# A fused eight-sequence network on one core: the late layers as two interleaved streams of half the tokens

## The chip, the core and the metric

The kernel runs on one core of a Trainium2 chip, as one program. A core has a matrix engine (TensorE, PE in the rows; its weight loads are listed apart as PEld), VectorE (DVE), ScalarE (ACT), GpSimd (POOL) and SyncE (SP), which here only issues transfers. Each engine works through its own queue of instructions in order, and the engines hold each other up by semaphores alone. All work is in float32. The metric is the device time of one execution in microseconds (us).

## The reference, cut to what matters

```python
def reference(...):                       # x: 8 sequences x 1024 tokens x 256 channels, float32
    x = x + 0.5 * ffn(layernorm(x))       # silu(x Wg^T) * (x Wu^T), then Wd^T; 768 hidden
    x = x + delta(layernorm(x))           # 16 heads, keys of 64, values of 128
    x = x + 0.5 * ffn(layernorm(x))       # from here on: the late layers
    x = x + 0.5 * shift_ffn(layernorm(x))
    x = x + block_attention(layernorm(x)) # 16 heads of 16, blocks of 64 tokens, rotary, causal
    x = x + 0.5 * shift_ffn(layernorm(x))

# delta: causal convolution of 4 taps and silu on q, k, v; q and k normalised; per token
S = a_t * (S - b_t * k_t (k_t S)) + k_t v_t
o_t = S q_t                               # then a root-mean-square norm and Wo

# shift_ffn: xp is x one token earlier
r = sigmoid((mu_r * x + (1 - mu_r) * xp) Wr^T)
k = (mu_k * x + (1 - mu_k) * xp) Wk^T
out = r * (relu(k)^2 Wv^T)
```

## The kernel before

The 8 sequences are handled one after the other, each in 2 **groups** of 512 tokens: 16 groups, four to a pass of a hardware loop. A group goes through the first feed-forward layer, through projections and convolution, and then through the **recurrence** of the delta layer: 8 **chunks** of 64 tokens (`CHUNKS`), in which the per-token rule is solved for 64 tokens at once.

The steps of chunk c on TensorE (`recurrence`, from L2081): `old_state` (keys times the state), `from_state` and `output` of the chunk before, `output_t` of the chunk before that (behind `normal_out`, a wait for VectorE's `normalise`), `solve` (behind VectorE's `right_side`), `new_state` (behind ScalarE's copy of the solution), and `keys_t` of the next chunk. VectorE (from L952) does `right_side`, `s_update`, `keys`, `mean_square` and `normalise`; ScalarE (from L1460) copies the solution, squares the output and copies transposed outputs; GpSimd (from L1199) computes the root for `normalise`, and in chunks 0 to 2 solves the second half of the chunks' small triangular systems, column by column (`substitute`, columns 1 to 30). Its result goes through memory by SyncE's transfers (`spill`, `scatter`, L407 to L417) and is needed on TensorE in chunk 3 (the wait for `d_back`).

The **late layers** of one group (`tail` on each engine: second feed-forward layer, token shift "s", block attention, token shift "u") are run in the recurrence of the *next* group. `tail` is a generator on each engine; `next(rest)`, through `fill(n)`, emits one piece of it. `FILL_FIRST = 10` pieces come ahead of chunk 0. Then the table `FILL` says how many pieces go to three places of each chunk: on TensorE behind `old_state`, behind `solve` and `output`, and behind `keys_t`; on VectorE the first two lie between `right_side` and `s_update`, the third behind `keys` and `mean_square` and ahead of `normalise` of the chunk before. Behind the last group the late layers run alone, with nothing between them.

```python
FILL = [(2, 2, 2)] * 5 + [(1, 1, 1)] * 3 + [(0, 0, 0)]
```

The pieces have names by half of the group (0 or 1, 256 tokens each): `x0s` the transposes of half 0 for the shift "s", `x0a` those for attention, `x0u` those for "u"; `q00` a query and key product; `sc00` to `sc03` scores, `pt00` to `pt03` transposed weights and `av00` to `av03` weighted values of half 0; `oa0`, `ao0` the output's transposes and product. Half 1's attention starts when half 0's is done. TensorE writes each into one of three PSUM banks, in turns, in the fixed order of `tail_ring`; `claim` (L1630) waits until the engine that read the bank's last content has freed it. Further waits of TensorE named below: `transposed` (L1636) for the normalised tokens, `weighted` for the transposed weights (L1708), `normal_out` (L2068) for VectorE's normalised output. On VectorE `mix` makes the shift's two inputs, `rotate` the rotary products, `soft` masks the scores and subtracts the maximum, `sums` adds the exponents that ScalarE made, `scaled` divides the weighted values, `values` adds the shift's result. On GpSimd `rstd` is a layer norm's root and `masked_keys` spreads the keys over heads.

## Time and profile before

| | |
|---|---|
| time before, median of 3 runs | 7938.85 us (7925.99 to 7946.14) |
| the profiled execution's own time | 7923.61 us |
| its span | 7921.5 us |
| mean granted clock of TensorE, as a share of full speed | 0.901 |
| TensorE busy | 6393.1 us, 81% of the span |
| VectorE busy | 4580.4 us, 58% |
| ScalarE, GpSimd busy | 2614.0 us, 33%; 2274.8 us, 29% |

The span is the stretch from the first to the last instruction in the trace of one execution. Busy times of the engines lie beside each other, so they don't add up to the span. The granted clock is the share of TensorE's full speed in a stretch: its two levels are 1.2 and 2.4 GHz, so 0.5 would be the lower one throughout. A row of a timeline has the start, the length, the engine, the line, the operation with its tiles, and in brackets how long the engine was idle before it and what ended that.

### The profile page before, as it was taken

Reading aid. Unit: us, or ns where it says so; the run is one execution under the profiler, and the core shown is the slowest. Engines: PE = TensorE matmul, PEld = TensorE weight load, DVE = VectorE, ACT = ScalarE, POOL = GpSimd, SP = SyncE. Lnnn points to the kernel's source line nnn. Section 1 sums busy time; section 2 is a strip of 40 time slices with the busy share of each in tenths; the row PEclk is TensorE's granted clock in tenths of the full one; section 3 lists DMA queues with packets and bytes.
Section 4 is the critical chain, followed back from the end, with each engine's and each line's share of the span. In section 5 each row is a group of like instructions: output and inputs, shape, how many; then the busy total and the mean of one; then the engine's idle time right before and its main releaser. Section 6 shows DMA issues by size and latency. Waiting matters only on the chain. (4 is left out here: it accounts for less than half of the span.)

```text
span 7921.5 us, 162593 instructions
## 1 busy us (share of the span) xinstructions
PE 6393.1 (81%) x60192; PEld 4617.5 (58%) x60192; DVE 4580.4 (58%) x9651; ACT 2614.0 (33%) x5275; POOL 2274.8 (29%) x3893
## 2 busy tenths in 40 slices
PE   7787887877878788787878878788787887878776
PEld 4565656656565565655656566565655656556564
DVE  6556564655656546565565746557565465755653
ACT  3224242332424224242242423324242252423321
POOL 2414223141321413224142331413214132241321
PEclk9898898989989898898988989899898998989898
DMA  1100001001010110001100110011001100111000
GB/s 52 28 36 21 26 30 36 28 21 38 25 28 28 27 43 21 22 32 27 39 21 26 31 34 28 21 38 31 22 28 27 43 21 22 33 25 39 21 27 3
DMA packets 376536, 226.37 MB, mean 29 GB/s; under 512 B 336896, under 2 KB 353920, under 8 KB 367488
## 3 DMA queue, kind: packets, MB, share of 16 engines
q1 hardware_dynamic: 375680, 215.29, 9.4%
q8 instruction: 496, 8.13, 0.4%
q14 instruction: 360, 2.95, 0.1%
HBM read 156.54 MB, written 58.72 MB: 27 GB/s over the span
## 5 line engine op out<-in xcount | busy, mean ns | idle before, releaser
L1562 PE MATMUL PS<-BIG 32*32 32x32 f32 (+3 forms) x23744 | 1095.7, 258 | 330.4 <-PEq L1708 194.8
L800 DVE SCALAR_TENSOR_TENSOR PS<-BIG,CW,PS 128x512 f32<-128x512 f32 x1536 | 1155.9, 753 | 203.5 <-DVEq L798 125.2
L1562 PEld LDWEIGHTS PS<-BIG 64*64 64x64 f32 (+2 forms) x23744 | 913.9, 135 | 514.5 <-issue 500.4
L1562 PE MATMUL PS<-XT,BIG 128*128 128x512 f32 x2048 | 1048.3, 644 | 49.7 <-PEq L1885 49.7
L1565 PE MATMUL PS<-CST,BIG 128*128 128x128 f32 x3536 | 602.2, 312 | 536.2 <-PEq L1638 209.8
L1565 PEld LDWEIGHTS PS<-CST,BIG 128*128 128x128 f32 x3536 | 447.1, 158 | 684.4 <-issue 668.8
L1062 POOL TENSOR_TENSOR RSTD<-VAR,NHALF 128x2 f32<-128x2 f32 x202 | 141.9, 702 | 1981.7 <-POOLq L1061 1981.7
L1562 PEld LDWEIGHTS PS<-XT,BIG 128*128 128x128 f32 x2048 | 390.4, 202 | 386.1 <-issue 377.5
L1562 PE MATMUL PS<-BIG,CST 128*128 128x256 f32 (+1 forms) x1360 | 499.3, 512 | 102.0 <-PEq L1955 95.6
L1223 POOL TENSOR_TENSOR FR<-MS,NHALF 128x8 f32<-128x8 f32 x128 | 209.9, 1640 | 1249.6 <-POOLq L1222 982.2
L1145 POOL TENSOR_TENSOR BIG<-BIG 128x30 f32<-128x30 f32 (+14 forms) x960 | 517.2, 539 | 136.4
L1142 POOL TENSOR_TENSOR BIG<-BIG 128x30 f32<-128x30 f32 (+14 forms) x960 | 474.1, 494 | 177.2 <-POOLq L1206 53.8
L1562 PE MATMUL PS<-XT,WG 128*128 128x256 f32 (+1 forms) x1200 | 450.1, 502 | 44.6 <-PEq L1632 25.2
L1562 PE MATMUL PS<-BIG,VO 128*128 128x256 f32 x2080 | 466.6, 382 | 0.9 <-PEq L2203 0.9
L1562 PEld LDWEIGHTS PS<-CST,BIG 64*64 64x64 f32 (+1 forms) x4224 | 347.2, 180 | 192.4 <-issue 191.6
L1562 PEld LDWEIGHTS PS<-BIG,CST 128*128 128x128 f32 x1360 | 263.3, 205 | 308.6 <-issue 282.6
L1562 PEld LDWEIGHTS PS<-BIG,VO 128*128 128x128 f32 x2080 | 395.8, 191 | 62.3 <-issue 8.9
L1562 PE MATMUL PS<-XT,WU 128*128 128x256 f32 (+1 forms) x1200 | 410.1, 466 | 0.0
L1562 PE MATMUL PS<-CST,BIG 64*64 64x64 f32 (+1 forms) x4224 | 354.3, 250 | 32.2 <-PEq L1852 19.9
L1562 PE MATMUL PS<-S,KQ 64*64 64x128 f32 x8192 | 366.2, 328 | 13.6 <-PEq L2100 13.4
L1397 ACT ACTIVATE BIG<-PS 128x512 f32<-128x512 f32 x512 | 303.9, 594 | 211.5 <-ACTq L1396 211.3
L1562 PE MATMUL PS<-WD,BIG 128*128 128x256 f32 x1584 | 352.5, 381 | 21.6 <-PEq L1606 18.2
(148 smaller groups left out, 9994.9 us busy)
## 6 DMA issues: line engine op xcount, KB each, us to landing
BIG<-in_wv SPq DMA_DIRECT2D x16, 2048.0 KB, 7.5
BIG<-in_wo SPq DMA_DIRECT2D x16, 2048.0 KB, 7.5
BIG<-in_wq SPq DMA_DIRECT2D x16, 1024.0 KB, 4.9
BIG<-in_wk SPq DMA_DIRECT2D x16, 1024.0 KB, 7.5
cells_in<-BIG SPq DMA_DIRECT2D x128, 128.0 KB, 2.7
BIG<-cells_in SPq DMA_DIRECT2D x32, 512.0 KB, 3.7
cells_out<-BIG SPq DMA_DIRECT2D x32, 512.0 KB, 3.2
cells_nat<-BIG SPq DMA_DIRECT2D x32, 512.0 KB, 4.1
```

The source lines that it names most:

```text
L800: op = v.scalar_tensor_tensor(y, pre[:, j:j + G], CW[:, i * TAPS + j:i * TAPS + j + 1], y, ALU.mult, ALU.add)
L1062: q.tensor_tensor(out=RSTD[:, 2 * k:2 * k + 2], in0=VAR[:, 2 * k:2 * k + 2], in1=NHALF[:, 0:2], op=ALU.pow).then_inc(rstd_ready, 1)
L1142: q.tensor_tensor(out=tmp, in0=each(cells[:, 0:j, j], j, w), in1=over(cells[:, j, j + 1:SUB], j, w), op=ALU.mult)
L1145: q.tensor_tensor(out=cells[:, 0:j, j + 1:SUB], in0=cells[:, 0:j, j + 1:SUB], in1=tmp, op=ALU.add)
L1223: q.tensor_tensor(out=FR[:, :], in0=MS[:, :], in1=NHALF[:, :], op=ALU.pow).then_inc(fr_ready, 1)
L1397: a.activation(TH[:, (i % 2) * G:(i % 2) * G + G], conv_bank(i), ACT.Tanh, scale=0.5).then_inc(cth_ready, 1)
L1562: return nc.tensor.matmul(out_, l, r, start=start, stop=stop)
L1565: return nc.tensor.matmul(out_, in_, ident, is_transpose=True, start=True, stop=True)
```

## The change

The late layers of the two halves become two generators of their own, `late(0)` and `late(1)`, of 20 steps each. `SLOTS` numbers 24 slots, three to a chunk, and `LATE_AT` says in which slots each stream takes a step: half 0 in slots 1 to 20, half 1 in slot 3 and then in slots 5 to 23. So half 1 follows half 0 by two slots at first and three after, and the two attentions overlap. On TensorE a slot has two parts, half 0's step and half 1's, and a chunk now has six places: behind `old_state` (half 0), in front of `solve` (half 1), behind `solve` and `output` (half 0), in front of `new_state` (half 1), behind `new_state` (half 0) and behind `keys_t` (half 1). On the other engines a slot's steps of both halves stand next to each other, at the same three places of a chunk as before, but with one slot at each place in all chunks. The order of the PSUM ring follows the slots. Scores, weights, masked keys, values and output get buffers for each half, laid into memory that was free at that time; the transposed tokens `XT` are kept by halves, and `mix` of half 0 copies one more column pair.

```diff
 HG = G // 2
 SC_W = 12300
 FILL_FIRST = 10
-FILL = [(2, 2, 2)] * 5 + [(1, 1, 1)] * 3 + [(0, 0, 0)]
+FILL = [(1, 1, 1)] * CHUNKS + [(0, 0, 0)]
+SLOTS = 3 * CHUNKS
+LATE_AT = ((*range(1, 21),), (3, *range(5, 24)))
...
+def late_steps(h):
+
+    names = {0: [f"x{h}s"], 1: [f"k{h}s", f"r{h}s"], 2: [f"v{h}s"], 3: [f"x{h}a"], 4: [f"q{h}0", f"q{h}1", f"va{h}"]}
+    names.update({5: [f"vd{h}0", f"vd{h}1"], 6: [f"kt{h}0", f"kt{h}1"], 7: [f"sc{h}0"], 8: [f"sc{h}1"]})
+    for i in range(5):
+        names[9 + i] = ([f"av{h}{i - 1}"] if i else []) + ([f"pt{h}{i}"] if i < 4 else []) + ([f"sc{h}{i + 2}"] if i < 2 else [])
+    names.update({14: [f"oa{h}"], 15: [f"ao{h}"], 16: [f"x{h}u"], 18: [f"k{h}u", f"r{h}u"], 19: [f"v{h}u"]})
+    return names
+
+
 def tail_ring():
 
     order = ["x0f", "x1f"]
-    order += [f"g0{m}" for m in range(HT)]
-    for m in range(HT):
-        order += [f"g1{m}"] + {0: ["d0"], 4: ["x0s"]}.get(m, [])
-    order += ["k0s", "r0s", "d1", "v0s", "x1s", "k1s", "r1s", "x0a", "q00", "q01", "v1s", "va0", "vd00", "vd01", "x1a"]
-    for h in range(2):
-        if h == 1:
-            order += ["q10", "q11", "va1", "x0u", "vd10", "vd11"]
-        order += [f"kt{h}0", f"kt{h}1", f"sc{h}0", f"sc{h}1"]
-        for i in range(4):
-            order += [f"pt{h}{i}"] + ([f"sc{h}{i + 2}"] if i < 2 else []) + [f"av{h}{i}"]
-        order += [f"oa{h}", f"ao{h}"]
-    order += ["k0u", "r0u", "v0u", "x1u", "k1u", "r1u", "v1u"]
+    order += [f"g0{m}" for m in range(HT)] + ["g10", "d0", "g11", "g12", "g13"]
+    for n in range(SLOTS):
+        order += {0: ["g14", "g15"], 1: ["d1"]}.get(n, [])
+        for h in range(2):
+            if n in LATE_AT[h]:
+                order += late_steps(h).get(LATE_AT[h].index(n), [])
     return {name: i % 3 for i, name in enumerate(order)}, order
...
+                    xt = XTH[:, :, h, :]
                     if h == 0:
                         v.tensor_copy(xt[:, :, 0], prev)
+                        v.tensor_copy(XTH[:, :, 1, 0], xt[:, :, HG])
                         dve.drain()
                     else:
-                        v.tensor_copy(prev, xt[:, :, G])
-                    old = xt[:, :, HG * h:HG * h + HG]
-                    v.tensor_tensor(out=v3(XD, KT), in0=xt[:, :, HG * h + 1:HG * h + HG + 1], in1=old, op=ALU.subtract)
+                        v.tensor_copy(prev, xt[:, :, HG])
+                    old = xt[:, :, 0:HG]
+                    v.tensor_tensor(out=v3(XD, KT), in0=xt[:, :, 1:HG + 1], in1=old, op=ALU.subtract)
...
+
+                def late(h):
+
+                    mix(h, 0)
+                    yield
+                    yield
+                    yield
+                    yield
+                    values(h, 0)
+                    yield
+                    normal(h, x, TXN, txn_ready)
+                    yield
+                    yield
+                    yield
+                    rotate(h, 0)
+                    rotate(h, 1)
+                    yield
+                    yield
+                    spread(h, 0)
+                    spread(h, 1)
+                    yield
+                    yield
+                    yield
+                    yield
+                    soft(h, 0)
+                    yield
+                    yield
+                    soft(h, 1)
+                    sums(h, 0)
+                    yield
+                    yield
+                    soft(h, 2)
+                    sums(h, 1)
+                    yield
+                    yield
+                    scaled(h, 0)
+                    soft(h, 3)
+                    sums(h, 2)
+                    yield
+                    yield
+                    scaled(h, 1)
+                    sums(h, 3)
+                    yield
+                    yield
+                    scaled(h, 2)
+                    yield
+                    yield
+                    scaled(h, 3)
+                    yield
+                    yield
+                    yield
+                    yield
+                    ps, free = ring(f"ao{h}")
+                    dve.wait_ge(ao_ps, 1)
+                    dve.sem_inc(ao_ps, -1)
+                    v.tensor_tensor(out=half(x, h), in0=half(x, h), in1=ps, op=ALU.add).then_inc(free, 1)
+                    dve.drain()
+                    stats(h, x)
+                    yield
+                    normal(h, x, TXN, txn_ready)
+                    yield
+                    mix(h, 1)
+                    yield
+                    yield
+                    yield
+                    yield
+                    yield
+                    yield
+                    values(h, 1)
+                    yield
...
+                streams = late(0), late(1)
+                for n in range(SLOTS):
+                    if n == 0:
+                        hidden(1, 4)
+                        hidden(1, 5)
+                    if n == 1:
+                        down(1)
+                    now = [streams[h] for h in range(2) if n in LATE_AT[h]]
+                    for s in now:
+                        next(s)
+                    if n == 2:
+                        normal(1, x, TXN, txn_ready)
+                    for s in now:
+                        next(s)
+                    yield
...
+                def late(h):
+
+                    yield
+                    yield
+                    rstd(h)
+                    yield
+                    yield
+                    rotated()
+                    yield
+                    yield
+                    pool.wait_ge(qkt_ready, 1)
+                    pool.sem_inc(qkt_ready, -1)
+                    masked_keys(h, 0)
+                    masked_keys(h, 1)
+                    yield
+                    yield
+                    masked_keys(h, 2)
+                    yield
+                    masked_keys(h, 3)
+                    yield
+                    pool.wait_ge(km_used[h], 1)
+                    pool.sem_inc(km_used[h], -1)
+                    yield
+                    yield
+                    yield
...
+                streams = late(0), late(1)
+                for n in range(SLOTS):
+                    if n == 1:
+                        rstd(1)
+                    for h in range(2):
+                        if n in LATE_AT[h]:
+                            next(streams[h])
+                    yield
...
+                streams = late(0), late(1)
+                for n in range(SLOTS):
+                    if n == 0:
+                        gate_up(1, 4)
+                        gate_up(1, 5)
+                    if n == 1:
+                        down(1)
+                    for h in range(2):
+                        if n in LATE_AT[h]:
+                            next(streams[h])
+                        if n == SLOTS - 1 and h == 1:
+                            for free in ring_free:
+                                pe.wait_ge(free, 1)
+                                pe.sem_inc(free, -1)
+                        yield
...
                     if c >= 1:
                         from_state(c - 1)
                         output(c - 1, 0)
+                    fill(1)
...
                         output(c - 1, 1)
                     if c == CHUNKS - 1:
                         break
-                    fill(FILL[c][1])
+                    fill(1)
                     if c == 3:
                         copied()
                         inverse_q(1, 1, bank(2))
                     if c >= 5:
                         copied()
                         projected(c - 5)
+                    fill(1)
                     new_state(c)
+                    fill(1)
                     if c in (2, 4):
                         copied()
                     if c == 3:
...
                     if c >= 5:
                         added()
                     keys_t(c + 1)
-                    fill(FILL[c][2])
+                    fill(1)
                     if c == 3:
                         pe.wait_ge(kh_ready, 1)
                         pe.sem_inc(kh_ready, -1)
                         inverse_t(1, 0, bank(2))
                 last = CHUNKS - 1
                 new_state(last)
-                fill(FILL[last][1])
+                fill(2)
                 copied()
                 projected(last - 5)
                 normal_out()
                 from_state(last)
                 output(last, 0)
                 output(last, 1)
-                fill(FILL[last][2])
+                fill(2)
                 added()
                 output_t(last - 1, 0)
...
```

The first listing is of VectorE, between chunks 5 and 6 of the recurrence. `S<-S,CE,PS` is the state's update, `BIG<-PS,DCR` the keys, `MS` the mean square, and the rows that wait for `fr_ready` are `normalise`. Before:

```order
L916 SCALAR_TENSOR_TENSOR S<-S,CE,PS 128x128 [waits snew_ps]
L916 SCALAR_TENSOR_TENSOR S<-S,CE,PS 128x128 x3
L916 SCALAR_TENSOR_TENSOR S<-S,CE,PS 128x128 [waits snew_ps]
L916 SCALAR_TENSOR_TENSOR S<-S,CE,PS 128x128 x3
L924 TENSOR_TENSOR BIG<-PS,DCR 128x512 [waits ktr_ps]
L931 TENSOR_REDUCE MS<-BIG 128x4 [waits sqo_ready] x2
L935 SCALAR_TENSOR_TENSOR MS<-MS,ST 128x8
L905 TENSOR_TENSOR BIG<-PS,FR 128x512 [waits fr_ready]
L905 TENSOR_TENSOR BIG<-PS,FR 128x512
```

After:

```order
L943 SCALAR_TENSOR_TENSOR S<-S,CE,PS 128x128 [waits snew_ps]
L943 SCALAR_TENSOR_TENSOR S<-S,CE,PS 128x128 x3
L951 TENSOR_TENSOR BIG<-PS,DCR 128x512 [waits ktr_ps]
L958 TENSOR_REDUCE MS<-BIG 128x4 [waits sqo_ready] x2
L962 SCALAR_TENSOR_TENSOR MS<-MS,ST 128x8
L582 COPY XT<-PREV 128x2 [waits txs_ready]
L583 COPY XT<-XT 128x2
L588 TENSOR_TENSOR BIG<-XT 128x512
L592 SCALAR_TENSOR_TENSOR BIG<-BIG,MU,XT 128x256 x4
L662 TENSOR_TENSOR BIG<-PS,NBR 128x128 [waits av_ps]
L932 TENSOR_TENSOR BIG<-PS,FR 128x512 [waits fr_ready]
L932 TENSOR_TENSOR BIG<-PS,FR 128x512
```

Half 0's second `mix` (`XT`, `MU`) and the last `scaled` of half 1 (`BIG<-PS,NBR`) now stand between the mean square and `normalise`.

The second is of TensorE at the same place: `CST,KQ` is `keys_t`, `S,KQ` of 64x128 is `old_state`, and the row that waits for `on_ready` is `output_t` behind `normal_out`. Before:

```order
L1562 MATMUL PS<-CST,KQ 64x64 [waits wo_free]
L1562 MATMUL PS<-CST,KQ 64x64 x7
L1562 MATMUL PS<-CST,KQ 64x64 [waits ktr_even]
L1562 MATMUL PS<-CST,KQ 64x64 x7
L1565 MATMUL PS<-CST,BIG 128x128 [waits ring_free1,ob_ready]
L1565 MATMUL PS<-CST,BIG 128x128 x3
L1562 MATMUL PS<-S,KQ 64x128 [waits s_ready]
L1562 MATMUL PS<-S,KQ 64x128 x15
L1562 MATMUL PS<-WOUT,BIG 128x256 [waits kh_ready,oat_ready,ring_free2]
L1562 MATMUL PS<-WOUT,BIG 128x256 x3
L1565 MATMUL PS<-CST,BIG 128x128 [waits on_ready]
```

After:

```order
L1583 MATMUL PS<-CST,KQ 64x64 [waits wo_free]
L1583 MATMUL PS<-CST,KQ 64x64 x7
L1583 MATMUL PS<-CST,KQ 64x64 [waits ktr_even]
L1583 MATMUL PS<-CST,KQ 64x64 x7
L1583 MATMUL PS<-BIG 64x32 [waits ring_free0,pt_ready]
L1583 MATMUL PS<-BIG 64x32 x7
L1583 MATMUL PS<-S,KQ 64x128 [waits s_ready]
L1583 MATMUL PS<-S,KQ 64x128 x15
L1586 MATMUL PS<-CST,BIG 128x128 [waits kh_ready,on_ready]
L1586 MATMUL PS<-CST,BIG 128x128 x3
L1583 MATMUL PS<-S,KQ 64x128 x16
```

The output's transposes (waiting for `ob_ready`) and its product `ao` (`WOUT`) are gone from this place, and a weighting of half 1 (`BIG 64x32`) stands there; the transposes of `x0u` have moved in front of `keys_t`, where they don't show here.

The third is of GpSimd in chunk 2: rows of `BIG<-BIG` are the substitution, and `BIG<-BIG,CST` are masked keys. Before:

```order
L1145 TENSOR_TENSOR BIG<-BIG 128x20x11
L1223 TENSOR_TENSOR FR<-MS,NHALF 128x8 [waits ms_ready]
L1081 TENSOR_TENSOR BIG<-BIG,CST 128x256 [waits qkt_ready]
L1081 TENSOR_TENSOR BIG<-BIG,CST 128x256 x3
L1081 TENSOR_TENSOR BIG<-BIG,CST 128x256 [waits km_used]
L1081 TENSOR_TENSOR BIG<-BIG,CST 128x256
L1142 TENSOR_TENSOR BIG<-BIG 128x210
L1145 TENSOR_TENSOR BIG<-BIG 128x21x10
```

After:

```order
L1168 TENSOR_TENSOR BIG<-BIG 128x210
L1171 TENSOR_TENSOR BIG<-BIG 128x21x10
L1168 TENSOR_TENSOR BIG<-BIG 128x198
L1171 TENSOR_TENSOR BIG<-BIG 128x22x9
L1168 TENSOR_TENSOR BIG<-BIG 128x184
L1171 TENSOR_TENSOR BIG<-BIG 128x23x8
L1168 TENSOR_TENSOR BIG<-BIG 128x168
L1171 TENSOR_TENSOR BIG<-BIG 128x24x7
L1168 TENSOR_TENSOR BIG<-BIG 128x150
L1171 TENSOR_TENSOR BIG<-BIG 128x25x6
L1108 TENSOR_TENSOR BIG<-BIG,CST 128x256 [waits qkt_ready]
L1108 TENSOR_TENSOR BIG<-BIG,CST 128x256 x3
```

Half 0's first masked keys have moved from in front of column 21 of the substitution to behind column 25.

## Rows read from the trace of the kernel before

**Rows 1.** Stretches of one group's recurrence: length, then busy us (instructions) by engine, PEclk.
```profile
4123.57:4368.48 244.91, 189.23 (x2482) 155.67 (x2482) 130.93 (x331) 57.61 (x100) 63.51 (x87) 0.89 0.09 27
4123.57:4224.73 101.16, 71.63 (x825) 57.55 (x824) 56.42 (x135) 19.98 (x35) 43.21 (x67) 0.82 0.07 18
4224.73:4368.48 143.75, 117.60 (x1657) 98.11 (x1658) 74.50 (x198) 37.62 (x65) 20.30 (x20) 0.93 0.10 33
4154.33:4192.31 37.98, 26.13 (x280) 21.17 (x282) 20.29 (x48) 5.79 (x10) 16.38 (x22) 0.77 0.00 1
4309.51:4335.76 26.25, 22.23 (x260) 18.90 (x260) 12.90 (x39) 5.79 (x10) 2.33 (x2) 1.00 0.01 2
```

**Rows 2.** Waits of TensorE, same group: us in total, times, longest.
```profile
PE PS L1565 <- PEq L1638: 12.5, 4, 5.3
PE PS L1562 <- PEq L1632: 11.6, 4, 7.4
```

**Rows 3.** Timeline of TensorE between chunks 5 and 6: start, length, [idle before].
```profile
4304.45 1.10 PE L1562 MATMUL PS<-S,KQ 64*64 64x128 f32 x32 [0.57 <-PEq L2100]
4305.48 1.99 PE L1562 MATMUL PS<-WOUT,BIG 128*128 128x256 f32 x8
4309.73 0.63 PE L1565 MATMUL PS<-CST,BIG 128*128 128x128 f32 x4 [2.26 <-PEq L2069]
```

**Rows 4.** The late layers alone, behind the last group, columns as in 1.
```profile
7772.00:7921.50 149.50, 87.31 (x565) 63.23 (x564) 62.52 (x136) 25.27 (x42) 18.06 (x25) 0.81 0.01 4
```

**Rows 5.** Waits of TensorE in that stretch.
```profile
PE PS L1562 <- PEq L1632: 24.4, 10, 5.2
PE PS L1562 <- PEq L1708: 15.0, 8, 3.7
```

**Rows 6.** Timeline, two mixes and a shift.
```profile
4130.82 1.67 DVE L580 SCALAR_TENSOR_TENSOR BIG<-BIG,MU,XT 128x256 f32<-128x256 f32 x4
...
4158.56 2.69 DVE L580 SCALAR_TENSOR_TENSOR BIG<-BIG,MU,XT 128x256 f32<-128x256 f32 x4
...
4161.55 0.76 PE L1562 MATMUL PS<-BIG,WKR 128*128 128x256 f32 x1 [7.38 <-PEq L1632]
```

**Rows 7.** Timeline of VectorE between chunks 5 and 6.
```profile
4302.15 2.16 DVE L916 SCALAR_TENSOR_TENSOR S<-S,CE,PS 128x128 f32<-128x128 f32 x8 [0.61 <-DVEq L913]
4304.22 0.68 DVE L924 TENSOR_TENSOR BIG<-PS,DCR 128x512 f32<-128x512 f32 x1
...
4306.17 0.17 DVE L935 SCALAR_TENSOR_TENSOR MS<-MS,ST 128x8 f32<-128x8 f32 x1
4308.30 1.29 DVE L905 TENSOR_TENSOR BIG<-PS,FR 128x512 f32<-128x512 f32 x2 [1.96 <-DVEq L904]
```

**Rows 8.** Timeline of GpSimd in chunk 2, first and last of ten.
```profile
4199.05 1.02 POOL L1142 TENSOR_TENSOR BIG<-BIG 128x210 f32<-128x210 f32 x1
...
4205.98 0.49 POOL L1145 TENSOR_TENSOR BIG<-BIG 128x150 f32<-128x150 f32 x1
```

**Rows 9.** Timeline of SyncE's queue behind the substitution.
```profile
4215.59 0.34 SPq L407 DMA_DIRECT2D cells_out<-BIG  x1
...
4222.34 1.38 SPq L417 DMA_DIRECT2D BIG<-cells_nat  x2
```

**Rows 10.** DMA issues: KB each, median us to landing.
```profile
BIG<-cells_nat SPq DMA_DIRECT2D x64, 128.0 KB, 3.7
```

**Rows 11.** Timeline of ScalarE, one exponent.
```profile
4202.21 0.63 ACT L1315 ACTIVATE BIG<-BIG 128x512 f32<-128x512 f32 x1 [1.82 <-ACTq L1314]
```

**Rows 12.** VectorE by line, same group: busy, mean ns of one.
```profile
L630 DVE TENSOR_TENSOR BIG<-BIG,AMX 128x512 f32<-128x512 f32 x8 | 6.9, 861 | 0.6
L628 DVE TENSOR_REDUCE AMX<-BIG 128x8 f32<-128x512 f32 x8 | 5.5, 686 | 0.7
L626 DVE TENSOR_TENSOR BIG<-PS,CST 128x512 f32<-128x512 f32 x8 | 5.5, 686 | 11.7 <-DVEq L625 11.7
...
L590 DVE SCALAR_TENSOR_TENSOR XB<-BIG,XB 128x512 f32<-128x512 f32 x4 | 3.2, 810 | 0.4
```

364 lines of the change are left out of this document (114 added, 250 removed).

## The prediction

> **What bounds the kernel now.** First the table by stretches: one group's recurrence, with the previous group's late layers between its steps, lasts 244.91 us, and TensorE works for 189.23 of them [rows 1]. No other engine comes near: VectorE has 130.93, ScalarE 57.61, GpSimd 63.51. So 55.7 us a group are TensorE's waits, and the mean clock of 0.89 adds time, since matmuls at the lower level (1.2 instead of 2.4 GHz) take twice as long. The first three chunks wait 101.16 - 71.63 = 29.5 us at 0.82, the last five 26.2 us at 0.93. Chunk 1 is worst (11.9 us at 0.77), chunk 6 best (4.0 us at 1.00).
>
> Then TensorE's waits by line [rows 2]: the normalised tokens of a transposition (`transposed`), and a PSUM bank or mixed tokens in `claim` and `shift`, together 24.1 us, the longest 7.4. Both belong to the late layers; the recurrence's own normalised output is another, shorter one [rows 3]. A late step is issued some microseconds after its producer was asked for; what counts is how much other work of TensorE lies between.
>
> Behind the last group the late layers run alone: 149.50 us with 87.31 of TensorE at 0.81 [rows 4], and of its waits 24.4 us are again for a bank or mixed tokens and 15.0 for attention's transposed weights (`weighted`) [rows 5].
>
> **The change part by part.** No matmul is added or removed; VectorE gets one 128x2 copy more for each mix of half 0, a column pair against the four 128x256 operations of the mix itself (I count it as nothing; at worst it is part of the hand-overs below). What moves is the order. I walked one group in the new order with the trace's durations at the full clock, engine by engine, and wrote down each wait of TensorE.
>
> *Chunks 0 to 2.* Half 0's mix is followed at once by its `shift`, which waits 4.2 (mix 1.67 alone, 2.69 beside GpSimd [rows 6], with subtraction, copy and hand-over, less the new state in front); the two old waits for a mix were like it, the worst 7.38 [rows 6]. I add 0.9 for the first FFN. In chunk 1 half 0's transposes wait 4.4 (3.5 to 5.2) because VectorE does half 1's mix and then the normalisation; half 1's `shift` waits 4.2 for the bank of `q00`, freed by a rotation that stands behind state update, keys and mean square: from 4302.15 to 4306.34 in a like place, 4.2 [rows 7]. In chunk 2 the scores need masked keys, and GpSimd now does columns 21 to 25 of the substitution first: from 4199.05 to 4206.47, 7.4 us [rows 8]. The transposes, new state and keys in front hide the rest, 4.8 remain, and 0.4 elsewhere. Sum 0.9 + 4.2 + 4.4 + 4.2 + 4.8 + 0.4 = 18.9 against 29.5 today.
>
> *Chunk 3.* The substitution on GpSimd ends when it did, and the trip through memory behind it keeps its length: from 4215.59 to 4222.34 + 1.38 + 3.7 for the landing, 11.8 us [rows 9, 10]. TensorE arrives earlier, so part of what was won becomes a wait there: 4.4. Half 1's first score now waits for the bank of half 0's `av00`, scaled behind keys and mean square, from 4304.22 to 4306.34 [rows 7], 2.1 and with scaling and hand-over 3.0. The inverse's last copy stands on ScalarE behind two exponents (0.63 each [rows 11]), whose scores VectorE treats one after the other (0.69 + 0.69 + 0.86 [rows 12]): 4.5. The normalised output 2.4, small ones 0.4. Sum 14.7.
>
> *Chunks 4 and 5.* The output's copy behind an exponent: 2.24 + 0.63 = 2.9. The bank of `av03`, scaled behind state update, keys and mean square: 4.2 and hand-over, 4.3. Small ones 0.3; in chunk 5 3.9, mostly the normalised output. Sum 11.4.
>
> *Chunks 6 and 7.* Here the order listings show it. Today VectorE updates the state at 4302.15 and normalises at 4308.30, of which 1.96 us are idle, waiting for GpSimd's root [rows 7]; TensorE has `ao` in front (1.99) and waits 0.57 and 2.26 [rows 3]. After, VectorE does half 0's second mix (2.7) and a scaling (0.3) inside that pause: 3.0 - 1.96 = 1.0 later. TensorE has a weighting there (0.7, as long as the transposes beside it) in place of `ao`, and x0u's transposes in place of `oa`'s: 0.57 + 2.26 + 1.0 + 1.99 - 0.7 = 5.1, and 5.3 with the hand-over to the mix. One chunk later the values' 1.5 (0.69 + 0.81, [rows 12]) and the other mix (2.6) stand there, 4.1 in place of 3.0: 1.1 more, of which half 0's last value products on TensorE take back 0.9: 5.5. With small ones of 1.5, and 6.2 in the group's end where half 1's last steps run alone: 18.5.
>
> *Sum.* 18.9 + 14.7 + 11.4 + 18.5 = 63.5 at the full clock. The same walk through the old order gives 66 where the trace has 55.7: waits shrink when matmuls in front run at half clock, and the chains on the other engines don't. I scale alike: 63.5 x 55.7 / 66 = 53.6, so -2.1 a group, -34 us over 16 groups. Bounds: nothing scaled, +7.8 a group; half of the 26.1 us of waits in chunks 3 to 5 hidden as well, 13 more won.
>
> *The last group's late layers.* Two streams fill each other's waits. The attention of one half has 7.5 of the 15.0 us at `weighted` [rows 5] and as much again in front of its scores, banks and output, 15; half 1's vanish between half 0's matmuls (-15), and of 24.4 us at `claim` and `shift` [rows 5] I take half, -13. That is -28, to 121; at best half of today's 62 us of waits goes (-31), at worst nothing.
>
> *Total.* -34 - 28 = -62. In the profiled execution (7923.61 of its own, span 7921.5) that is 7862; the median of the runs is 15 above it, so 7938.85 - 62 = **7877 us**.
>
> **A rule that speaks against it.** The clock's rows first: chunk 1, with the wait of 7.38, was granted 0.77, and chunk 6, whose waits sum to 4.0, was granted 1.00 [rows 1, 6]. My sum leaves the clock alone. It has nine waits of 4.2 to 5.5, spread over seven chunks; today the longest at two lines are 5.3 and 7.4 [rows 2]. The Trainium skill (TensorE: Matmul & The Clock Gate, "HAM oscillation — how this bites in real kernels") says that a wait between bursts of matmuls throttles TensorE again, so that each burst starts cold and the cost is paid at every wait. By that rule several middling waits cost more than one long one, and the result would be the first rival below; today's chunks 1 and 6 agree with it as far as they go.
>
> **The rivals.**
> - *The clock falls in chunks 3 to 7 (slower).* New waits of 4.3 to 5.5 stand where today the clock is 0.93. If it falls to the 0.82 of the first chunks, 0.11 x 143.75 us at a busy share of 0.82 are 12.9 a group, +207, in all 8084; half of that fall gives 7981. Middle 8030. It decides from (62 + 24) / 16 = 5.4 us a group, a clock below 0.88. Against it: waits shared among chunks, none above 5.5.
> - *VectorE's queue (slower).* Late work stands in front of `normalise`; a piece whose input is late delays the recurrence itself. If nothing of the waits is covered, idle time is 63.5: +7.8 x 16 - 28 = +97, 8036. It makes the kernel slower than measurable from 3.3 us a group. For it: 2.69 against 1.67 for a mix beside GpSimd [rows 6].
> - *More is won.* The 7.38 wait is gone and chunks 0 to 2 go from 0.82 to 0.90: 0.08 x 71.63 = 5.7 a group, -92: 7785. With the return from memory hidden too (4.4) 7715.
> - *Nothing comes of it.* TensorE's waits move from the front chunks to 3 to 7 and the lone layers win little: 7915 to 7960.
>
> **How the numbers follow.** The forecast (7820 to 7915) 0.30, more won 0.22, nothing 0.18, the clock 0.17, VectorE's queue 0.13. Under 0.3% (24 us) a measurement here can't tell a change from none. Faster 0.30 + 0.22 = 0.52, same 0.18, slower 0.17 + 0.13 = 0.30. The range goes from 7700 (all of "more won", 0.08 below) to 8060 (between the clock's two prices, 0.08 above).
>
> **What would show it.** Right: idle time of chunks 0 to 2 near 19 to 20 us; a wait of 4 us or more for the return from memory in chunk 3 that was not there; waits for the normalised output of some 5 us in front of chunks 6 and 7; the lone late layers near 121 us; clocks as before by chunk. Wrong: chunks 3 to 7 below 0.88; the waits for PSUM banks longer than 4.5, since both streams share three banks in one fixed order, which I could only walk through; or VectorE idle in front of `normalise`, with a late step as the cause.

## The result, and the profile after

The changed kernel takes 8004.58 us (median of 4 runs, 7997.82 to 8016.46) against 7932.42 us of the kernel before in the same runs: a ratio of 1.0091, with a 95% interval of 1.0073 to 1.0108. It is 72 us slower, where 62 us faster was forecast.

The first view is again the table by stretches, of the ninth group of the changed kernel: the whole recurrence, chunks 0 to 2, chunks 3 to 7, and chunks 1 and 6 alone (columns as in [rows 1]).

```profile
4164.90:4415.71 250.81, 195.57 (x2481) 160.32 (x2481) 130.69 (x333) 57.27 (x100) 61.25 (x87) 0.87 0.08 25
4164.90:4254.62 89.72, 69.46 (x745) 53.32 (x744) 48.41 (x122) 16.56 (x29) 41.56 (x66) 0.89 0.04 13
4254.62:4415.71 161.09, 126.11 (x1736) 106.99 (x1737) 82.28 (x213) 40.71 (x71) 19.69 (x23) 0.86 0.11 31
4190.96:4223.17 32.21, 24.63 (x241) 18.12 (x242) 17.88 (x44) 5.79 (x10) 17.39 (x24) 0.84 0.00 1
4348.73:4383.82 35.09, 27.17 (x272) 22.84 (x272) 13.93 (x41) 6.28 (x11) 2.33 (x2) 0.89 0.00 1
```

Beside [rows 1] the first three chunks have gone from 101.16 to 89.72 us, with less idle time (20.3 for 29.5) and a clock of 0.89 for 0.82. The last five have gone from 143.75 to 161.09 us: 35.0 us idle for 26.2, and 0.86 for 0.93. Idle time of the whole is as it was (55.2 for 55.7); TensorE is busy for 195.57 us in place of 189.23 with the same matmuls, because more of them run at the lower clock.

The waits of TensorE in the same group, in the columns of [rows 2]: L2078 is `normal_out`, L1714 the scores (masked keys, or the bank), L1655 and L1661 are what L1632 and L1638 were.

```profile
PE PS L1586 <- PEq L2078: 18.8, 5, 6.2
PE PS L1583 <- PEq L1714: 12.9, 4, 4.6
PE PS L1583 <- PEq L1655: 9.2, 4, 4.6
PE PS L1586 <- PEq L1661: 3.6, 2, 3.4
```

The waits of the late layers at `transposed` and `claim` have shrunk, from 24.1 to 12.8 us. `normal_out`, the recurrence's own wait, is now the largest. How that comes is seen between chunks 5 and 6, on VectorE and on TensorE, as in [rows 7] and [rows 3].

```profile
4339.90 2.15 DVE L943 SCALAR_TENSOR_TENSOR S<-S,CE,PS 128x128 f32<-128x128 f32 x8 [0.35 <-DVEq L940]
...
4343.92 0.17 DVE L962 SCALAR_TENSOR_TENSOR MS<-MS,ST 128x8 f32<-128x8 f32 x1
...
4345.40 1.67 DVE L592 SCALAR_TENSOR_TENSOR BIG<-BIG,MU,XT 128x256 f32<-128x256 f32 x4
4346.99 0.28 DVE L662 TENSOR_TENSOR BIG<-PS,NBR 128x128 f32<-128x128 f32 x1
4347.52 1.29 DVE L932 TENSOR_TENSOR BIG<-PS,FR 128x512 f32<-128x512 f32 x2 [0.25 <-DVEq L931]
```

```profile
4342.31 1.10 PE L1583 MATMUL PS<-S,KQ 64*64 64x128 f32 x32
4348.96 1.08 PE L1586 MATMUL PS<-CST,BIG 128*128 128x128 f32 x4 [5.54 <-PEq L2078]
```

The chain on VectorE, from the state's update to `normalise`, is 7.62 us long where it was 6.15: the mix fills the pause that was there, and adds 1.5. But TensorE, with nothing of weight behind `old_state`, waits 5.54 us for it, where it had `ao` to do and waited 2.26. 

The late layers alone, behind the last group, from the same step on as [rows 4]:

```profile
7861.60:7997.60 136.00, 88.43 (x568) 64.30 (x568) 61.99 (x138) 25.75 (x43) 18.44 (x25) 0.81 0.01 5
```

They take 136.00 us in place of 149.50: 13.5 us won, at the same clock.

A sum over many groups makes the rest comparable. For each kernel below, over the first 15 groups: mean length of the recurrence with the group's end behind it; TensorE's idle time in it (pauses of at least 0.15 us); **half-clock work**, which is the time at the lower clock less the idle time inside it, so that half of it is lost; and the **falls** of the clock to its lower level. Length less idle time less half of the half-clock work is 170 to 172 us in each kernel; it is 176 where matmuls were added.

| kernel | time, us | against before (95%) | length | idle | half-clock work | falls |
|---|---|---|---|---|---|---|
| before | 7932.42 | | 247.3 | 57.4 | 37.1 | 8.3 |
| changed | 8004.58 | 1.0091 (1.0073 to 1.0108) | 252.1 | 55.8 | 50.9 | 10.9 |
| normalise first | 7988.34 | 1.0056 (1.0038 to 1.0074) | 249.0 | 52.6 | 51.0 | 10.7 |
| before, two delays | 8011.63 | 1.0093 (1.0073 to 1.0112) | 251.9 | 60.1 | 41.4 | 9.1 |
| before, one longer wait | 7972.31 | 1.0054 (1.0038 to 1.0071) | 249.3 | 59.9 | 36.4 | 8.1 |
| half 1 ahead, both places | 7840.43 | 0.9879 (0.9860 to 0.9899) | 242.1 | 49.6 | 44.4 | 8.6 |
| half 1 ahead of solve's place | 7862.46 | 0.9918 (0.9898 to 0.9937) | 242.8 | 50.9 | 42.6 | 8.7 |
| before, pieces at solve | 8067.51 | 1.0175 (1.0158 to 1.0192) | 255.0 | 61.8 | 42.7 | 9.0 |
| scalings early | 8010.66 | 1.0094 (1.0074 to 1.0115) | 251.1 | 56.0 | 47.4 | 10.3 |
| scalings and inverse | 7953.22 | 1.0025 (1.0013 to 1.0037) | 247.5 | 53.9 | 43.7 | 9.6 |
| busy in the wait | 7999.95 | 1.0090 (1.0073 to 1.0107) | 249.7 | 49.9 | 47.2 | 9.7 |
| combined | 7703.56 | 0.9711 (0.9695 to 0.9727) | 232.5 | 46.1 | 29.8 | 7.2 |
| combined, last chunk covered | 7631.73 | 0.9632 (0.9612 to 0.9652) | 229.0 | 45.6 | 23.8 | 6.1 |
| the same, columns early | 7637.55 | 0.9634 (0.9618 to 0.9650) | 229.0 | 43.0 | 30.4 | 7.3 |

So the difference is: 16 x (55.8 - 57.4) = -26 of idle time, 16 x (50.9 - 37.1) / 2 = +110 of half-clock work, -13.5 of the lone layers, -7 of TensorE's other time in the recurrence and +13 between the recurrences. That makes 76, as far as the two profiled executions lie apart (spans of 7997.6 and 7921.5 us); the medians differ by 72.

By stretch, as means of the same 15 groups: chunks 0 to 2 got 13.0 us shorter (idle time from 30.3 to 20.3, half-clock work from 20.4 to 14.8), chunks 3 to 5 got 8.7 us longer (17.5 to 21.8, and 11.9 to 26.0), chunks 6 and 7 got 9.0 us longer (9.6 to 13.7, and 5.0 to 10.1). Most of the added half-clock work lies in chunks 3 to 5, between waits for scores, for the inverse and for copies.

### The profile page after: what moved, and what is told of

Its sections match the earlier page's. It is cut to its first block and busy times, and to the rows that moved or that the text cites. A ratio compares the mean times of both kernels' runs of the same rounds, so it can differ in the third digit from the quotient of the medians.

```text
span 7997.6 us, 162627 instructions
## 1 busy us (share of the span) xinstructions
PE 6506.3 (81%) x60192; PEld 4689.5 (59%) x60192; DVE 4580.8 (57%) x9685; ACT 2609.9 (33%) x5275; POOL 2239.0 (28%) x3893
## 5 line engine op out<-in xcount | busy, mean ns | idle before, releaser
L827 DVE SCALAR_TENSOR_TENSOR PS<-BIG,CW,PS 128x512 f32<-128x512 f32 x1536 | 1156.2, 754 | 195.3 <-DVEq L825 117.1
L1583 PE MATMUL PS<-BIG 64*64 64x128 f32 (+3 forms) x23200 | 1096.4, 261 | 198.6 <-PEq L1714 85.6
L1583 PEld LDWEIGHTS PS<-BIG 64*64 64x64 f32 (+2 forms) x23200 | 933.6, 140 | 351.6 <-issue 335.8
L1586 PE MATMUL PS<-CST,BIG 128*128 128x128 f32 x3536 | 594.8, 309 | 548.0 <-PEq L2078 299.7
L1583 PE MATMUL PS<-BIG,CST 128*128 128x256 f32 (+1 forms) x1360 | 516.2, 525 | 108.6 <-PEq L1964 97.6
L1171 POOL TENSOR_TENSOR BIG<-BIG 128x30 f32<-128x30 f32 (+14 forms) x960 | 492.9, 513 | 136.4
L1168 POOL TENSOR_TENSOR BIG<-BIG 128x30 f32<-128x30 f32 (+14 forms) x960 | 467.6, 487 | 185.4 <-POOLq L1232 55.5
L1583 PEld LDWEIGHTS PS<-CST,BIG 64*64 64x64 f32 (+1 forms) x4224 | 326.4, 165 | 186.4 <-issue 185.6
L1583 PE MATMUL PS<-S,KQ 64*64 64x128 f32 x8192 | 394.4, 339 | 0.0
L943 DVE SCALAR_TENSOR_TENSOR S<-S,CE,PS 128x128 f32<-128x128 f32 x1024 | 275.7, 341 | 205.1 <-DVEq L940 205.1
L1583 PE MATMUL PS<-WD,BIG 128*128 128x256 f32 x1584 | 353.8, 381 | 24.8 <-PEq L1629 18.5
```

What stands on the lines that cost most here:

```text
L827: op = v.scalar_tensor_tensor(y, pre[:, j:j + G], CW[:, i * TAPS + j:i * TAPS + j + 1], y, ALU.mult, ALU.add)
L943: i = v.scalar_tensor_tensor(S[:, new + m * DV:new + m * DV + DV], S[:, old + m * DV:old + m * DV + DV], CE[:, decay_at(c, m):decay_at(c, ...
L1168: q.tensor_tensor(out=tmp, in0=each(cells[:, 0:j, j], j, w), in1=over(cells[:, j, j + 1:SUB], j, w), op=ALU.mult)
L1171: q.tensor_tensor(out=cells[:, 0:j, j + 1:SUB], in0=cells[:, 0:j, j + 1:SUB], in1=tmp, op=ALU.add)
L1583: return nc.tensor.matmul(out_, l, r, start=start, stop=stop)
L1586: return nc.tensor.matmul(out_, in_, ident, is_transpose=True, start=True, stop=True)
```

## The experiments

**Two delays in the kernel before.** Does a wait of that length cost more than itself? The kernel before gets VectorE work in front of `normalise`, and nothing else.

```diff
                     fill(FILL[c][2])
+                    if c in (5, 6):
+                        for _ in range(4):
+                            v.tensor_reduce(AMX[:, :], v3(S[:, 0:512], HB), AX, ALU.add)
+                            dve.drain()
                     if c >= 1:
                         normalise(c - 1, 0)
```

> The kernel before, with four added reductions of 128x512 (2.8 us, result unused) on VectorE ahead of normalise at the ends of chunks 5 and 6, and nothing else changed. The waits for the normalised output there, 2.3 and 1.7 us, should become about 5 and 4.5, as in the changed kernel: +5.6 us of idle time a group. Theory A: the clock of chunk 6, 1.00 before, falls, with 5 to 10 us more of half-clock time in chunks 6 and 7: +2.5 to 5 more a group, in all +130 to +170: 8060 to 8100. Theory B (idle time alone): +90, 8020.

It took 73 us more than the kernel before (8011.63 against 7938.64). TensorE's wait at `normal_out` over the run, in the kernel before (L2069) and with the delays (L2073):

```profile
PE PS L1565 <- PEq L2069: 97.9, 48, 2.3
```

```profile
PE PS L1569 <- PEq L2073: 151.0, 48, 3.7
```

Idle time grew by 2.7 us a group and not by 5.6, since VectorE had been waiting 1.96 us there for GpSimd's root anyway [rows 7], which the expectation had forgotten. Half-clock work grew by 4.3 us, that is 2.2 lost. So 2.7 + 2.2 = 4.9 a group, and the measured 73 us are 4.6: the clock added most of the idle time's price again. The time lies just under theory B's 8020, but by a smaller idle time and a share of the clock, so it is no mark for B.

**One longer wait in the kernel before.** The same 2.8 us of work, in front of half 1's first mix, where TensorE already waits 7.4 us [rows 6].

```diff
                 normal(0, x, TXN, txn_ready)
+                for _ in range(4):
+                    v.tensor_reduce(AMX[:, :], v3(S[:, 0:512], HB), AX, ALU.add)
+                    dve.drain()
                 mix(1, 0)
```

> The kernel before, with four added reductions of 128x512 on VectorE (2.8 us, result unused) ahead of half 1's first mix, behind which TensorE already waits 7.4 us; nothing else changed. It is the counterpart of the two separate delays ahead of normalise, which took 73 us. If the clock's cost comes once for each separate wait: the wait becomes 10.2 and no fall is added, +2.8 a group, +45 us: 7980. If it grows with the sum of idle time: +2.8 and about 2 more for the clock, +75: 8010. If that wait is covered by something else: 7940.

```profile
PE PS L1562 <- PEq L1632: 231.3, 105, 7.5
```

```profile
PE PS L1565 <- PEq L1635: 269.5, 106, 9.6
```

The longest wait at that line became 9.6 us (7.5 over the run before), idle time grew by 2.5 us a group, half-clock work by nothing (36.4 for 37.1) and the time by 42 us (7972.31 against 7929.84). About the same idle time as in the last experiment cost 42 us in one wait that was already long, and 73 us in two that had been short. So the price of the clock does not follow the sum of idle time: the longer wait added no fall (8.1 a group for 8.3), the two short ones, as many as before but each longer, did (9.1). The Trainium skill (TensorE: Matmul & The Clock Gate, "HAM oscillation — how this bites in real kernels") has the cost paid at each wait between bursts; the two runs agree as far as they go, at 0 against 2.2 us a group. They also differ in place (a chunk at 0.77 and two at 0.87 and 1.00), which was not tested apart.

**Half 1's steps ahead.** Both of half 1's first two places on TensorE are moved up to half 0's: behind `old_state` and behind `solve`. Buffers, streams, ring and the other engines stay as changed.

```diff
-                    fill(1)
+                    fill(2)
                     if c == 4:
...
-                    fill(1)
                     if c == 3:
                         copied()
                         pe.wait_ge(d_back, 96)
...
-                    fill(1)
+                    fill(2)
                     if c == 3:
                         copied()
                         inverse_q(1, 1, bank(2))
...
-                    fill(1)
                     new_state(c)
```

> The changed kernel with the places on TensorE undone in part: half 1's steps stand directly behind half 0's, behind old_state and behind solve, instead of in front of solve and of new_state. Two streams, buffers, ring and the other engines are as in the change. If the places of half 1's steps cost the time: back to 7940 or less. If it is the waits of VectorE's queue and the clock (theory A), nearly nothing changes: 7960 to 8050, with the same waits of 3 to 6 us in chunks 3 to 7.

7840.43 us: my theory A missed it by 120 us, and the rival that the place costs the time had its size right. The second run has only the first two hunks of that diff:

> Half of the placing experiment alone: half 1's steps move from in front of solve to behind old_state (and so ahead of the wait for the normalised output); those in front of new_state stay. Theory P (the change took away the matmuls that used to lie between old_state and the wait for the normalised output, so VectorE's chain is no longer covered): nearly all of the 165 us that both moves gave, 7840 to 7880, and the wait at normal_out falls from 300 us in all to about 170. If the move ahead of new_state carried the gain: 7920 to 8000.

7862.46 us, so 142 of the 164 us come from the place in front of `solve`. The wait at `normal_out` over the whole run, of the changed kernel and of this one:

```profile
PE PS L1586 <- PEq L2078: 299.7, 80, 6.2
```

```profile
PE PS L1586 <- PEq L2078: 168.0, 64, 6.2
```

It fell by 132 us, 8.2 a group, and 16 of 80 waits are gone; idle time in all fell by 4.9 a group, since other waits grew. Two of them, for the return from memory in chunk 3 and for half 1's attention output, which took 0 and 3.5 us over the run of the changed kernel:

```profile
PE PS L1583 <- PEq L2131: 80.1, 16, 6.5
PE PS L1586 <- PEq L1813: 68.0, 17, 4.1
```

So the place decides what the same steps are worth: what stands between `old_state` and `normal_out` covers VectorE's chain, be it work or a wait of its own, and the change had moved half of it behind. This move repays the 72 us, but it does not undo them where they arose. Of the 9.3 us by which a group got shorter, 5.3 lie in chunks 0 to 2, where the change had already won; half-clock work of chunks 3 to 7 is still 32.1 us (changed 36.1, before 16.8), and the wait in front of chunk 7 is 6.2 us as it was.

**The same move in the kernel before.** The mirror: its late pieces of chunks 5 to 7 go from behind `old_state` to in front of `solve`.

```diff
-                    fill(FILL[c][0])
+                    if c < 5:
+                        fill(FILL[c][0])
                     if c == 4:
...
                         inverse_q(1, 0, bank(2))
+                    if c >= 5:
+                        fill(1)
                     solve(c, 0)
```

> The kernel before, with the late piece of chunks 5, 6 and 7 that stands behind old_state moved to in front of solve, as the change places half 1's steps; nothing else. Theory P: the wait for the normalised output grows by the moved matmuls (about 1.3, 2.0 and 0.6 us at full clock), less the piece's own waits there: +2 to 3 us of idle time a group, +30 to 50, and with the clock +50 to 80: 7970 to 8020. If the place in front of solve is as good: 7940.

```profile
PE PS L1565 <- PEq L2069: 253.3, 64, 6.2
```

The time rose by 137 us (8067.51 against 7930.81), more than the 8020 expected and nearly twice what the whole change costs, with 253.3 us at `normal_out` for 97.9, and a longest wait of 6.2 for 2.3. Idle time is 4.4 a group more, half-clock work 5.6 more: 4.4 + 2.8 = 7.2 of the 7.7 us by which a group grew. The largest new wait, 6.1 us in front of chunk 5, is for the most part an old one moved: there the piece had itself waited 5.2 us for transposed weights (L1708) while VectorE got ready.

**Normalise first.** Is VectorE's order the cause? Its late steps at the ends of chunks 5 and 6 go behind `normalise` and `right_side`; only the scaling, split off as a piece of its own, stays in front.

```diff
...
                     right_side(c, 1)
+                    if c >= 6:
+                        fill(1)
                     fill(FILL[c][0])
...
                         mean_square(c - 1)
-                    fill(FILL[c][2])
+                    if c < 6:
+                        fill(1)
                     if c >= 1:
```

> The changed kernel, but VectorE does normalise (and right_side behind it) ahead of the late steps at the ends of chunks 5 and 6 (the mixes and the values; only the small scaling stays in front). TensorE's waits for the normalised output in front of chunks 6 and 7, 5.5 and 6.2 us, should fall to 2 to 3, so 6 to 7 us of idle time a group go. Theory A (waits of this length also bring the clock down, and that is where the 72 us came from): the half-clock time of chunks 6 and 7, 12 us a group, falls to 0 to 5 as well, 3 to 6 us more a group: 7795 to 7845 us in all. Theory B (only the idle time counts): -6.5 x 16 = -104, about 7900. Theory C (the late steps need that place on VectorE): new waits in shift take it back, 7980 or more.

```profile
PE PS L1594 <- PEq L2086: 245.3, 80, 4.2
```

7988.34 us, 16 us less than the change. The longest wait at `normal_out` only went from 6.2 to 4.2 us: with the mix gone, VectorE waits 1.5 to 2.0 us for GpSimd's root instead. The queue on VectorE is a quarter to a third of that wait. Theory A missed here: half-clock work of chunks 6 and 7 fell by only 1.2 us a group. So did theory C: `shift` waits as before (190.4 us over the run for 188.3). The recurrence got 3.1 us a group shorter, of which the stretches between the recurrences took back 1.5 (see the last section).

**Busy in the wait.** A direct test of the clock: matmuls in the wait itself.

```diff
                 def old_state(c):
+                    times = {6: 4, 7: 4}.get(c, 1)
+                    for n in range(times):
...
-                        if m >= PAIRS - 2:
+                            if m >= PAIRS - 2 and n == times - 1:
```

> The changed kernel, with old_state of chunks 6 and 7 computed four times instead of once, each pass writing the same values: 3.3 us of added matmuls a chunk at the full clock, put where TensorE would wait 5.5 and 6.2 us for the normalised output anyway. No other instruction moves. Theory A (TensorE's idle time brings the clock down, and matmuls at half clock behind it cost the time): the half-clock time behind these two waits, 12 us a group, mostly goes: -3 to -5 a group, 7920 to 7950, with more matmuls than before. Theory B (only the idle time itself counts): no change, 8000 to 8015.

Chunk 6 and 7 of the ninth group, of the changed kernel and with the added matmuls:

```profile
4348.73:4415.71 66.98, 54.26 (x552) 46.48 (x553) 29.49 (x84) 14.78 (x26) 6.99 (x6) 0.91 0.10 30
```

```profile
4343.63:4409.44 65.81, 55.79 (x649) 48.13 (x650) 29.50 (x84) 14.62 (x26) 7.00 (x6) 0.95 0.09 28
```

The clock there rose from 0.91 to 0.95 and the stretch got shorter, with 97 matmuls more recorded in it. Over a group idle time fell by 5.9 us, work rose by 5.5, half-clock work fell by 3.7: 2.4 us shorter, a little less than the 3 to 5 expected. The median did not move (7999.95): the projections between the recurrences, in which nothing was changed, took 195.3 us a group where the changed kernel takes 193.1, 2.2 us more. So the trace of the recurrence shows theory A's effect, small at these two waits, and the time is the one that theory B gave; added matmuls did not pay.

**Scalings early, and the inverse.** The banks for half 1's first and last scores are freed by two scalings; VectorE does them earlier.

```diff
...
                     s_update(c, 1)
+                    if c == 4:
+                        fill(1)
                     keys(c + 1)
+                    if c == 3:
+                        fill(1)
                     if c >= 1:
```

> The changed kernel, but VectorE does half 0's scalings earlier: scaled(0,0) ahead of the mean square at the end of chunk 3, scaled(0,3) ahead of keys and mean square at the end of chunk 4. They free the PSUM banks that half 1's first and last scores wait for, 3.1 and 4.6 us today; these should become about 1.6 and 2.5: -3.6 us of idle time a group. Theory A: the half-clock time of chunks 3 to 5, 32 us a group, falls by some 10 us too: -8 to -9 a group, 7860 to 7880. Theory B: -58, 7945. If the waits were for masked keys and not for the banks, nothing changes: 8000.

```profile
PE PS L1583 <- PEq L1714: 8.5, 3, 4.6
PE PS L1583 <- PEq L2113: 3.2, 1, 3.2
```

```profile
PE PS L1595 <- PEq L2125: 6.6, 1, 6.6
...
PE PS L1595 <- PEq L1726: 4.0, 3, 2.3
```

That is chunks 3 and 4 of the ninth group, before and after the edit. The banks' waits fell as expected (8.5 to 4.0 us with L1714 now L1726), and the wait for the inverse (L2113, now L2125) grew from 3.2 to 6.6: the first wait had only hidden the second. 8010.66 us, nothing won. The next run also takes that copy on ScalarE ahead of the exponent.

```diff
-                    fill(FILL[c][2])
                     if c == 3:
                         inverse_t(1, 0, bank(2))
+                    fill(FILL[c][2])
```

> The changed kernel with all its places on TensorE, with the two early scalings and, on ScalarE, the copy of the inverse ahead of the exponent at the end of chunk 3, on which the wait had moved. Chunks 3 and 4 should lose the waits of 3.1, 4.6 and 3.3 us down to about 1.3, 2.3 and 1: some 6 us of idle time a group. If each separate wait also brings one fall of the clock that costs about 2.3 us behind it (10.9 falls a group in the changed kernel, 8.3 before): two to three falls fewer, in all -11 to -13 a group, 7790 to 7830. If only idle time counts: -6, 7905. If the waits move on once more: 7980 or more.

```profile
PE PS L1598 <- PEq L2090: 363.7, 96, 6.2
```

7953.22 us: 51 less than the change and not 175 to 215. The wait for the inverse is gone, but `normal_out` rose from 299.7 to 363.7 us over the run: part of the waits had moved on to the uncovered place, and idle time fell by 1.8 us a group and not by 6. Half-clock work of chunks 3 to 5 fell from 26.0 to 17.7 us, the most that any single edit took from it: of the 14.1 us that the change had added there, 8.3 go with these waits.

**Combined.** Both moves of half 1's steps, normalise first, the early scalings and the inverse: no edit beyond those above.

> Both moves of half 1's steps, with normalise and right_side ahead of the late steps on VectorE at the ends of chunks 5 and 6, the two early scalings, and the copy of the inverse on ScalarE ahead of the exponent at the end of chunk 3. Against 7840 for the moves alone: the waits left there, 6.1 in front of chunk 7, 4.1 for half 1's output, 3.1 and 4.6 for banks, should fall to about 4, 1.5, 1.4 and 2.3: -8 us of idle time a group. With the clock (theory A) -11 a group, 7665; idle time alone (B) -8, 7710; if the waits only move on to the next place, as with the early scalings alone, 7800 or more.

7703.56 us. The moves alone gave 164 us, normalise first 16 and the last pair 51; together they give 301. In the recurrence itself they gave 10.0, 3.1 and 4.6 us a group apart and 19.6 together: idle time fell by less than the sum (9.7 for 11.3), half-clock work by more (21.1 for 13.6). Half-clock work of chunks 3 to 7 is back at 18.7 us (before 16.8, changed 36.1). The time is near the 7710 of "idle time alone", but by luck: against the moves alone idle time fell by 3.5 us a group and not by 8, and the clock gave the rest.

```profile
4116.23 0.98 PE L1603 MATMUL PS<-BIG 32*32 32x32 f32 x29 [6.03 <-PEq L2151]
```

This wait in chunk 3 is the one for the return from memory, for which the prediction had charged 4.4 in the changed kernel; there waits in front of it had used up the time, and it showed as soon as half 1's steps were moved.

The next two kernels go on from there. The first fills the wait in front of chunk 7:

```diff
-                    fill(2)
+                    fill(4 if c == 7 else 2)
...
                     new_state(c)
-                    fill(1)
+                    if c != 6:
+                        fill(1)
...
                     keys_t(c + 1)
-                    fill(1)
+                    if c != 6:
+                        fill(1)
```

> The combined kernel (7704), with the four steps of half 0 and 1 that stand at the end of chunk 6 and the empty ones of chunk 7 put behind old_state of chunk 7, that is into TensorE's wait of 4.1 us for the normalised output there: 1.9 us of value products and 0.6 of transposes. By theory P the wait falls to 1.5 to 2, with perhaps a fall of the clock fewer: -2.5 to -4.5 a group, 7630 to 7665. If these steps' own inputs come as late: 7690 to 7710.

7631.73 us, the lower end of what was expected: 72 us less than the last, the fastest kernel here, 3.7% under the kernel before. Its ninth group:

```profile
3978.50:4205.88 227.38, 184.14 (x2481) 152.06 (x2481) 131.31 (x333) 57.29 (x100) 62.29 (x87) 0.94 0.09 26
...
4064.81:4205.88 141.07, 115.34 (x1734) 98.17 (x1734) 82.25 (x213) 40.72 (x71) 20.00 (x23) 0.96 0.12 34
```

Chunks 3 to 7 take 141.07 us at 0.96, with matmuls in the wait in front of chunk 7. This group is a good one, with 1.5 us at the return from memory where the mean is 5.6. In the mean of 15 groups chunks 3 to 7 take 145.3 us, just what they take in the kernel before; the whole gain of the recurrence, 18.3 us a group, lies in chunks 0 to 2. Between the two profiled executions, 88 us apart, some 28 us come from the stretches between the recurrences (193.5 us for 195.2), which the edit does not touch. The second lets GpSimd solve more columns early:

```diff
-                    if c < 3:
-                        substitute(1 + 10 * c, 6 + 10 * c)
+                    if c < 2:
+                        substitute(1 + 12 * c, 7 + 12 * c)
+                    if c == 2:
+                        substitute(25, 31)
+                        finish_cells()
```

(and 7 + 12c to 13 + 12c at the second place)

> As the last kernel, and GpSimd solves columns 1 to 24 in chunks 0 and 1 and 25 to 30 at the start of chunk 2, ahead of the masked keys, so that the trip through memory starts earlier. In the combined kernel TensorE waits 6.0 us in chunk 3 for its return and 2.4 us in chunk 2 for masked keys; both should fall to 0 to 2: -5 to -7 a group with a fall fewer, 7530 to 7580. If the late steps' roots, which then stand behind more columns, come too late instead: 7640 or more.

7637.55 us, no gain. The wait for the return fell from 5.6 to 3.2 us, but the one for the first masked keys rose from 2.4 to 4.1, and half-clock work from 23.8 to 30.4 a group took back the 2.6 us of idle time.

## Why the prediction was wrong

**Idle time: right in its sum.** Forecast -2.1 us a group, measured -1.6. The walk's parts were 18.9 us for the first three chunks, 26.1 for the next three and 18.5 for the last two; measured are 20.3, 21.8 and 13.7, so that the common scaling made the sum right and not each part. Most waits of the walk are in the trace at their place: half 0's `shift` 4.58 (4.2), half 1's 3.98 (4.2), first scores 4.41 (4.8), the banks 3.07 and 4.64 (3.0 and 4.3), the output's copy 2.35 (2.9), in front of chunks 6 and 7 5.54 and 6.24 (5.3 and 5.5). The transposes in chunk 1 came to 3.44 (4.4), the inverse to 3.25 (4.5). The return from memory (4.4) didn't show.

**The clock: the step that failed.** "My sum leaves the clock alone" put at nothing a term that measured +110 us: half-clock work went from 37.1 to 50.9 us a group, by +14.1 in chunks 3 to 5, +5.2 in chunks 6 and 7 and -5.6 in chunks 0 to 2. The first rival had the mechanism and the place, chunks 3 to 7 falling from 0.93 to 0.86; its lower price, 7981 for half the fall, and its middle, 8030, lie about 25 us to either side of the measured 8004.58; I gave it 0.17. The clock's rise in chunks 0 to 2, from 0.82 to 0.89, came too, as "more is won" had it, and gave 2.8 us a group, half of its price. That the waits of chunks 3 to 7 brought the clock down is shown by taking them away: half-clock work there falls from 36.1 to 27.9 us with the waits for banks and inverse shortened, and to 18.7 in the combined kernel.

Two things should have moved me. The scaling by 55.7 / 66 took off what half-clock work covers, as if this cover were free: it is paid for in work at half speed. And chunks 3 to 7 had a clock of 0.93 with two waits near 5 us (4.89 and 5.15 in the ninth group); the walk put five waits above 4 us there. With falls a group from 8.3 to 10.9, at about 4.6 us of half-clock work for each, 2.6 x 2.3 = 6.0 of the 6.9 us a group follow.

**The lone layers: right in kind, half the size.** -28 forecast, -13.5 measured. TensorE's waits in the lone layers now:

```profile
PE PS L1583 <- PEq L1655: 15.6, 7, 4.9
PE PS L1586 <- PEq L1661: 14.7, 4, 5.9
...
PE PS L1583 <- PEq L1731: 1.1, 1, 1.1
```

Half 1's attention did vanish between half 0's matmuls (`weighted`, now L1731, 1.1 us for 15.0), and `claim` and `shift` fell from 24.4 to 15.6 us, 9 for the forecast 13. But the waits at `transposed`, for which the sum had no term, rose from 8.0 to 14.7: the streams' beginnings and ends do not overlap enough. TensorE still waits 4.86 us for the first mix, 5.88 for half 0's transposes for attention and 3.80 for the last mix.

**VectorE's queue** was a rival and is not the cause: of 5 to 6 us at `normal_out`, taking the late steps out of the way gave 1.5 to 2. What neither forecast nor rivals said is how much the place on TensorE is worth. The walk had it in one subtraction (`ao` gone from in front of `normal_out`) and priced it correctly, without asking what the same steps would be worth one place earlier.

## What to carry to other kernels

When filler work is dealt out to more places, first ask which wait of the main chain each old place was covering: here steps behind `old_state` hid VectorE's chain and steps in front of `solve` did not. Moving half 1's steps ahead gave 142 us in the changed kernel, moving three pieces back cost 137 in the kernel before. Do not keep the clock constant in a sum that spreads waits: the two kernels have nearly the same idle time (57.4 and 55.8 us a group), and their half-clock work differs by 13.8. And when a wait is removed, look which wait stood behind it before counting the gain.

## What was not expected of the hardware

The stretch between two recurrences (projections and convolution) holds the same 1112 matmuls in every kernel, but does not take the same time. Two neighbouring groups of the kernel before, columns as in [rows 1]:

```profile
2963.28:3160.10 196.82, 169.12 (x1112) 107.35 (x1112) 134.95 (x230) 98.89 (x218) 75.26 (x152) 0.88 0.10 24
3448.07:3636.14 188.07, 161.05 (x1112) 100.94 (x1112) 134.93 (x231) 98.80 (x218) 75.22 (x152) 0.93 0.11 25
```

They differ by 8.8 us and in the clock, 0.88 and 0.93, with the same number of matmuls recorded and nearly the same time without one (27.7 and 27.0 us). Its mean over 16 groups goes from 192.4 us in the kernel before to 195.3 where matmuls fill waits of the recurrence and 195.2 in the combined kernel, with the same idle time in it (28 to 29 us). So 35 to 45 us won in the recurrence were lost there. What decides it was not settled.
